# Narrow attention: another order for the preparation of its first two batches

## The diff under test

In the masked stages (integer, boolean) both batches' keys are projected, split, stored and spread first, ahead of the first gathered rows; both batches' masks go ahead of the gathers on GpSimd. The second batch's queries are projected between the second and the third group of batch 0's pass 1, where its keys were; after the last group no projection is left. Queries and keys are spread by separate calls and have semaphores of their own for each buffer. In the causal stage both the keys and the queries of batch 1 stand between the second and the third group. The gather of batch b+2, which GpSimd issued after the masks of batch b, is issued after the masks of batch b+1 (batch 2's after the normalisation of batch 1). In the steps, SyncE waits on both halves of the spread instead of one, and keeps the order of the DMAs.

```diff
     def first_maxima(self, g, qt):
 
 
-        n = 2 + 2 * g + qt + (1 if g >= 2 else 0)
+        if self.kind == "causal":
+            n = 2 + 2 * g + qt + (2 if g >= 2 else 0)
+        else:
+            n = 3 + 2 * g + qt + (1 if g >= 2 else 0)
         return n, n % 2
+
+    def first_uses(self, w, b):
+
+        if self.kind == "causal":
+            return {(1, 0): 0, (0, 0): 1, (1, 1): 6, (0, 1): 7}[w, b]
+        return {(1, 0): 0, (1, 1): 1, (0, 0): 2, (0, 1): 7}[w, b]
...
@@ -1684,25 +1693,33 @@
         pe.wait_ge(*self.m.zeroed(1))
         pe.wait_ge(*self.weights_loaded(48))
         pe.wait_ge(*self.heads_taken(2))
+        def project(w, b):
+            n = self.first_uses(w, b)
+            if w:
+                self.t_keys(pe, b, b, n % 2, n, b)
+            else:
+                self.t_queries(pe, b, n % 2, n, b)
+
         if self.kind == "causal":
             self.t_xnt(pe, 0, 0)
-            self.t_keys(pe, 0, 0, 0, 0, 0)
+            project(1, 0)
         else:
-            self.t_keys(pe, 0, 0, 0, 0, 0)
+            project(1, 0)
+            project(1, 1)
             self.t_xnt(pe, 0, 0)
         for drained in (self.free[1], self.probs_drained, self.mixed_drained):
             pe.wait_ge(*drained(0))
-        self.t_queries(pe, 0, 1, 1, 0)
+        project(0, 0)
+        self.t_xnt(pe, 1, 1)
         for g in range(NG):
-            if g == 1:
-                self.t_xnt(pe, 1, 1)
             if g == 2:
-                self.t_keys(pe, 1, 1, 0, 6, 1)
+                if self.kind == "causal":
+                    project(1, 1)
+                project(0, 1)
             for qt in range(TPB):
                 self.t_pass1(pe, 0, 0, self.first_maxima(g, qt), g, qt)
-        self.t_queries(pe, 1, 1, 11, 1)
         self.t_values(pe, 0, 2)
-        self.t_max(pe, 3, 11)
+        self.t_max(pe, 3, 12)
         self.steps(self.k.nc.tensor, lambda b, s: self.t_step(pe, b, s))
         self.t_end(pe)
@@ -1809,26 +1826,31 @@
             dve.wait_ge(*self.before.x_written)
         dve.wait_ge(*self.weights_loaded(48))
         order.wait()
+        def split(w, b):
+            nth = 2 * b + 2 - w if self.kind == "causal" else 1 + b + 2 * (1 - w)
+            self.v_split(dve, w, self.first_uses(w, b) % 2, nth)
+
+        if self.kind != "causal":
+            split(1, 0)
+            split(1, 1)
         self.v_fetch(dve, order, 0, 0)
         self.v_stats(dve, order, 0)
+        self.v_scale(dve, 0)
+        self.v_fetch(dve, order, 1, 1)
         if self.kind == "causal":
-            self.v_scale(dve, 0)
-            self.v_split(dve, 1, 0, 1)
-        else:
-            self.v_split(dve, 1, 0, 1)
-            self.v_scale(dve, 0)
+            split(1, 0)
+        split(0, 0)
+        self.v_stats(dve, order, 1)
         dve.wait_ge(*self.misc_full(1))
-        self.v_fetch(dve, order, 1, 1)
-        self.v_stats(dve, order, 1)
-        self.v_split(dve, 0, 1, 2)
         self.v_scale(dve, 1)
         for g in range(NG):
             if g == 2:
-                self.v_split(dve, 1, 0, 3)
+                if self.kind == "causal":
+                    split(1, 1)
+                split(0, 1)
             for qt in range(TPB):
                 self.v_max(dve, self.first_maxima(g, qt), g, qt)
         self.v_max_t(dve, 0, 3)
-        self.v_split(dve, 0, 1, 4)
         self.v_step(dve, order, 0, 0)
         with k.nc.vector.Fori(0, (B - 4) // 2) as i, order.turns(i, (B - 4) // 2, 10 if self.fed else 6):
             for n in range(2):
...
@@ -1924,16 +1946,21 @@
         act.wait_ge(*self.weights_loaded(48))
         if self.biased:
             act.wait_ge(*self.biases_loaded(32 * (1 + GH)))
+        def split(w, b):
+            n = self.first_uses(w, b)
+            self.s_split(act, w, n % 2, n, b)
+
+        if self.kind != "causal":
+            split(1, 0)
+            split(1, 1)
+        self.s_xnt(act, 0, 0)
         if self.kind == "causal":
-            self.s_xnt(act, 0, 0)
-            self.s_split(act, 1, 0, 0, 0)
-        else:
-            self.s_split(act, 1, 0, 0, 0)
-            self.s_xnt(act, 0, 0)
-        self.s_split(act, 0, 1, 1, 0)
+            split(1, 0)
+        split(0, 0)
         self.s_xnt(act, 1, 1)
-        self.s_split(act, 1, 0, 6, 1)
-        self.s_split(act, 0, 1, 11, 1)
+        if self.kind == "causal":
+            split(1, 1)
+        split(0, 1)
         self.s_values(act, 0, 2)
         self.steps(nc.scalar, lambda b, s: self.s_step(act, b, s))
...
@@ -1950,13 +1977,15 @@
     def g_fed(self, pool, order):
 
         for b in range(2):
+            self.g_masks(pool, b, b, self.scores_full(0), self.probs_full(0))
+        for b in range(2):
             self.fed.gpsimd_gather(pool, b)
         for b in range(B):
             self.k.ln_pool(pool, order, TPB, self.stats, self.rstd, b + 1)
-            self.g_masks(pool, b, b % 2, self.scores_full(Step(b - 2).scores if b > 1 else 0),
-                         self.probs_full(16 * (b - 1) if b > 1 else 0))
-            if b + 2 < B:
-                self.fed.gpsimd_gather(pool, b + 2)
+            if b > 1:
+                self.g_masks(pool, b, b % 2, self.scores_full(Step(b - 2).scores), self.probs_full(16 * (b - 1)))
+            if 0 < b < B - 1:
+                self.fed.gpsimd_gather(pool, b + 1)
 
@@ -2007,20 +2036,22 @@
             sp.dma_start(rows.rearrange("j r n -> r j n"), self.m.terms[i * Q32:(i + 1) * Q32, which].bitcast(F32))\
                 .then_inc(self.stored[which].sem, 16)
 
-    def d_spread(self, sp, s, h):
+    def d_spread(self, sp, s, h, which):
 
         g = slice(2 * h, 2 * h + 2)
-        sp.dma_start(self.m.q[:, s, g, :].bitcast(F32),
-                     self.m.rows_q[s].rearrange("i j (d g) n -> (i j d) g n", g=NG)[:, g, :]).then_inc(self.spread[h].sem, 16)
+        if which == 0:
+            sp.dma_start(self.m.q[:, s, g, :].bitcast(F32),
+                         self.m.rows_q[s].rearrange("i j (d g) n -> (i j d) g n", g=NG)[:, g, :])\
+                .then_inc(self.spread[s][h].sem, 16)
+            return
         for i in range(GH):
             sp.dma_start(self.m.k_own[i * Q32 + HD:(i + 1) * Q32, s, g, i, :].bitcast(F32),
                          self.m.rows_k[s, i].rearrange("j (d g) n -> (j d) g n", g=NG)[:, g, :])\
-                .then_inc(self.spread[h].sem, 16)
-
-    def d_stored(self, sp, b):
-        for which in range(2):
-            sp.wait_ge(*self.stored[which](64 * (b + 1)))
-            apart(sp, self.k)
+                .then_inc(self.spread[s][h].sem, 16)
+
+    def d_stored(self, sp, b, which):
+        sp.wait_ge(*self.stored[which](64 * (b + 1)))
+        apart(sp, self.k)
 
@@ -2073,14 +2108,22 @@
         sp.wait_ge(*self.m.zeroed(1))
         for b in range(2):
             self.d_batch(sp, b, b)
+        masked = self.kind != "causal"
+        if masked:
+            for b in range(2):
+                self.d_store(sp, b, 1, self.first_uses(1, b))
+            for b in range(2):
+                self.d_stored(sp, b, 1)
+                for h in range(2):
+                    self.d_spread(sp, b, h, 1)
         for b in range(2):
-            self.d_store(sp, b, 1, 6 * b)
-            self.d_store(sp, b, 0, 11 if b else 1)
-            if b == 1:
-                self.d_max(sp, 0, 3)
-            self.d_stored(sp, b)
-            for h in range(2):
-                self.d_spread(sp, b, h)
+            for w in ([] if masked else [1]) + [0]:
+                self.d_store(sp, b, w, self.first_uses(w, b))
+            for w in ([] if masked else [1]) + [0]:
+                self.d_stored(sp, b, w)
+                for h in range(2):
+                    self.d_spread(sp, b, h, w)
+        self.d_max(sp, 0, 3)
         with k.nc.sync.Fori(0, (B - 2) // 2) as i:
             for s in range(2):
                 self.d_step(sp, 2 * i + s, s)
```

More of the change, by code:

```diff
@@ L1429, in __init__ @@
         self.stored = [c(f"attn_rows_stored{n}", 64 * B) for n in "qk"]
-        self.spread = [c(f"attn_rows_spread{h}", 80 * B) for h in range(2)]
+        self.spread = [[c(f"attn_rows_spread{b}{h}", 40 * B) for h in range(2)] for b in range(2)]
         self.max_spread = c("attn_max_spread", 16 * B)
@@ L1475, in t_pass1 @@
         if g % 2 == 0 and qt == 0:
-            pe.wait_ge(*self.spread[g // 2](80 * (b + 1)))
+            pe.wait_ge(*self.spread[s][g // 2](40 * (b - s) + 80))
         if g == 0 and qt == 0:
@@ L2039, in d_step @@
             self.d_batch(sp, b + 2, s)
-            sp.wait_ge(*self.spread[1](80 * (b + 1)))
-            apart(sp, self.k)
+            for h in range(2):
+                sp.wait_ge(*self.spread[s][h](40 * (b - s) + 80))
+                apart(sp, self.k)
             self.d_store(sp, s, 1, st.keys)
             self.d_store(sp, s, 0, st.queries)
-            self.d_stored(sp, b + 2)
+            for w in (1, 0):
+                self.d_stored(sp, b + 2, w)
             sp.wait_ge(*self.probs_full(16 * b + 8))
```

(24 more changed lines are left out.)

## The computation

```python
def _L1_xattn_ref(query, key, value, mask, w_q, w_k, w_v, w_o):
    Q = jnp.einsum('bsd,ed->bse', query, w_q).reshape(b, s, H, DK).transpose(0, 2, 1, 3)   # H = 16, DK = 8
    K = jnp.einsum('bsd,ed->bse', key, w_k).reshape(b, s, H, DK).transpose(0, 2, 1, 3)
    V = ...
    scores = jnp.einsum('bhqd,bhkd->bhqk', Q, K) / scale
    scores = jnp.where(mask[:, None, :, :] == 0, jnp.float32(-1000000000.0), scores)
    attn = jax.nn.softmax(scores, axis=-1)
    out = jnp.einsum('bhqk,bhkd->bhqd', attn, V)
    ...
x = x + jnp.tanh(g_ffn[0]) * _L0_ffn_ref(_layernorm(x), ...)              # sparse experts
x = x + jnp.tanh(g_xattn[1]) * _L1_xattn_ref(_layernorm(x, axis=-1), ctx_1024, ctx_1024, mask_BxSxS2_ik1, ...)
...
x = x + jnp.tanh(g_xattn[3]) * _L3_xattn_ref(_layernorm(x, axis=-1), ctx_1024, ctx_1024, mask_Bx1xSxS2_bk1, ...)
```

## The kernel as it stood

| | |
|---|---|
| time, median of 3 | 1769.44 us (1768.47 to 1772.93) |
| profiled execution: its time, its span | 1764.15 us, 1762.3 us |
| busy share of the span: PE, DVE, ACT, POOL | 78%, 48%, 40%, 21% |
| mean granted TensorE clock | 0.906 of full |
| chain that ended last, by engine | PE 47%, DVE 15%, issue 14%, ACT 14%, DMA 4%, POOL 3%, SPq 2% |
| DVE reduction of scores to maxima, L1730 | x192, 214.8 us busy, mean 1131 ns |
| PE idle before the masks' matmul of pass 1, L1497 | 38.6 us, of which 36.4 released by DMA attn_k_own<-attn_rows_k |

### Its profile

One profiled execution on the slowest core, in us unless ns is written; L12 is line 12 of the kernel. 1 busy time (PEld: TensorE's weight loads), 2 busy tenths in 40 slices (PEclk: granted clock), 3 DMA queues, 4 the chain that ended last, 5 costly groups with the idle time before them and its releaser, 6 DMA issues.

```text
span 1762.3 us, 29997 instructions
## 1 busy us (share of the span) xinstructions
PE 1375.6 (78%) x9690; PEld 1017.9 (58%) x9690; DVE 837.2 (48%) x2160; ACT 701.7 (40%) x1711; POOL 363.7 (21%) x389
## 2 busy tenths in 40 slices
PE   1559749999779999999999769659999469995880
PEld 0449726666456666666666559525666236664770
DVE  5452146664445555555455442235554335545542
ACT  0114305555246766666666314214444224452110
POOL 1335343330100000000000035322220100001646
PEclk9869969999889999999999769869999779996895
DMA  3325533430200000000010035432321033320462
GB/s 117 90 64 165 136 103 96 114 105 28 87 1 4 4 0 3 3 0 3 3 53 11 24 97 158 105 87 81 90 80 41 22 89 90 85 69 25 137 140 70
DMA packets 107528, 118.14 MB, mean 67 GB/s; under 512 B 17444, under 2 KB 85048, under 8 KB 106792
## 3 DMA queue, kind: packets, MB, share of 16 engines
q1 hardware_dynamic: 81176, 92.51, 17.6%
q0 software_dynamic: 7488, 15.35, 4.0%
q10 hardware_dynamic: 18768, 9.05, 1.7%
HBM read 84.08 MB, written 33.46 MB: 67 GB/s over the span
## 4 chain that ended last, share of the span: by engine, by line
PE 47%; DVE 15%; issue 14%; ACT 14%; DMA 4%; POOL 3%; SPq 2%; DVEq 1%; ACTq 0%; POOLq 0%
ACT shared L2357 7%; PE scores L701 6%; PE probs_ps L713 5%; ACT attn_work L2380 4%; PE probs_ps L1517 3%; PE probs_ps L1520 3%; PE mixed L1533 3%; PE scores L1497 3%; PE scores L1499 3%; DVE shared L2303 2%; PE scores L2190 2%; PE misc L2230 2%; DVE attn_neg_max L1730 2%; DVE wide_neg_max L2292 2%; PE misc L2176 1%
## 5 line engine op out<-in xcount | busy, mean ns | idle before, releaser
L1730 DVE TENSOR_REDUCE attn_neg_max<-scores 128x4 f32<-128x1024 f32 (+1 forms) x192 | 214.8, 1131 | 200.2 <-PE scores L1499 136.4
L1855 ACT ACTIVATE shared<-probs_ps 128x512 f32<-128x512 f32 (+1 forms) x384 | 196.0, 562 | 148.2 <-PE probs_ps L1520 145.6
L2357 ACT ACTIVATE shared<-scores,wide_neg_max 128x384 f32<-128x384 f32 x256 | 151.8, 593 | 162.1 <-DVE wide_neg_max L2292 115.8
L1520 PE MATMUL probs_ps<-attn_q,attn_k_own 128*128 128x256 f32 (+1 forms) x768 | 194.6, 364 | 0.0
L231 POOL TENSOR_SCALAR ln_var<-ln_mv 128x2 f32<-128x2 f32 (+2 forms) x41 | 9.4, 230 | 792.3 <-DVE ln_mv L223 770.2
L1100 POOL DMA_INDIRECT w_up<-moe_table_x,table_lists x138 | 132.6, 961 | 146.2 <-issue 70.6
L2292 DVE TENSOR_REDUCE wide_neg_max<-scores 128x1 f32<-128x384 f32 x256 | 130.6, 551 | 51.0 <-PE scores L2193 50.2
L1520 PEld LDWEIGHTS probs_ps<-attn_q,attn_k_own 128*128 128x128 f32 x768 | 145.4, 197 | 12.1
L701 PE MATMUL scores<-xnt_stage,w_up 128*128 128x256 f32 x552 | 136.1, 391 | 3.3 <-DVE xnt_stage L916 2.1
L1499 PE MATMUL scores<-attn_k_own,attn_q 128*128 128x512 f32 x256 | 136.6, 601 | 0.0
L1497 PE MATMUL scores<-attn_mask,ident_bf 128*128 128x512 bf16 x256 | 103.2, 403 | 38.6 <-DMA attn_k_own<-attn_rows_k 36.4
(11 more groups left out here) (274 smaller groups left out, 2337.6 us busy)
## 6 DMA issues: line engine op xcount, KB each, us to landing
w_up<-in_l_up SPq DMA_DIRECT2D x69, 256.0 KB, 2.5
attn_q<-attn_rows_q SPq DMA_DIRECT2D x48, 256.0 KB
attn_rows_k<-attn_work SPq DMA_DIRECT2D x96, 96.0 KB, 1.9
attn_rows_q<-attn_work SPq DMA_DIRECT2D x96, 96.0 KB, 1.9
attn_k_own<-attn_rows_k SPq DMA_DIRECT2D x192, 48.0 KB
moe_table_y<-w_up ACTq DMA_DIRECT2D x69, 128.0 KB
w_down<-in_l_down SPq DMA_DIRECT2D x2, 2048.0 KB, 7.9
attn_work<-in_l_mask SPq DMA_DIRECT2D x8, 512.0 KB, 4.2
```

Source lines behind the costliest of these rows:

```text
L1520: ins = nc.tensor.matmul(heads[:, i, seen], self.m.k_own[:, s, g, 2 * pair + i, kt * P:(kt + 1) * P], self.m.q[:, s, g, seen], start=False ...
L1730: nc.vector.tensor_reduce(self.m.neg_max[:, qt, :, g], scores, AX.X, ALU.max, negate=True).then_inc(self.scores_drained.sem, 1)
L1855: nc.scalar.activation(out, scores, ACT.Exp, scale=float(1 / np.sqrt(HD))).then_inc(self.probs_drained.sem, 1)
L2357: nc.scalar.activation(self.probs[:, p % 2, n, :], k.scores[:, n, 0:S + MEM], ACT.Exp, bias=self.neg_max[:, p % 2, n:n + 1], accum_out=sel ...
```

## On the chip

Run time stayed within half a per cent, up by 0.30%.

| | before | after |
|---|---|---|
| time, median of 19 runs | 1769.08 us (1766.21 to 1774.41) | 1774.58 us (1768.55 to 1781.71) |
| ratio after / before, 95% interval | | 1.0030 (1.0017 to 1.0043) |
| profiled execution, span | 1762.3 us | 1772.5 us |
| PE idle before the masks' matmul of pass 1 | 38.6 us (L1497) | 10.7 us (L1506) |
| POOL and DMA in the chain that ended last | 3%, 4% | 6%, 6% |

The kernel is slower by 0.3%, where about 1% faster was forecast. The profiled pair differs by 10.2 us, which lies within the spread of single runs; the medians carry the comparison, and the traces are compared stage by stage.

The account below looks back on a forecast made before the run. Where the change acts, a round trip was taken as the limit, not arithmetic or bandwidth. Gains of 10.4 + 10.4 + 3 + 2 less 8 were summed to about 17.5 us: 1752 us, range 1744 to 1763.

Parts of the forecast that it names:

- loses about 1.6 us in each of five steps, 8 us: Integer steps: the last gather, now for its own step, lands at 291.1 us, after VectorE's 289.64; costs 8 us.
- no loss: Boolean steps: the late gather, 1209.69 plus 2.45 us, still lands just ahead of VectorE's addition at 1212.44, costing nothing.
- The round trips: Stage beginnings: TensorE waits less for spread keys and queries, saving 10.4 us in integer, 10.4 in boolean, 3 in causal.
- TensorE [...] may stay on its faster clock: 1 us a stage: TensorE, less long idle, may keep its faster clock: 1 us a stage, entered in the sum as 2 us.
- The way to slower: Gathers 2.6 us late in all ten integer and boolean steps, round trips only 7 us shorter each: 1778 us; slower 0.05.

## Afterwards

### Why the prediction was wrong

**The main cause.** The change moved five GpSimd gathers of expert rows in each masked stage from one step ahead to the step that uses them, behind the mask that waits for the end of the step before. Moved alone, in the kernel before, that cost 29.1 us (1801.24 against 1772.12 us). With these gathers put back a step earlier and all else as changed, the kernel took 1748.54 us, 23.6 us less than before. Together that is the 5.5 us by which the changed kernel is slower (1774.58 against 1769.08 us).

**The step that failed: integer "loses about 1.6 us in each of five steps, 8 us", and none in boolean.** The mechanism was right, its size was not. With the late gather four integer steps took 116.66 us, with the early one 95.7, so 5.2 us a step. In the first of them, where a step of 23.78 became one of 28.87 us, the 5.1 us are:

- 1.5 us that the prediction saw: the gather's landing after 2.45 us against the moment at which VectorE is ready. It wrote 1.6; its own rows (issue at 288.69, VectorE's addition at 289.64) give 1.5.
- 1.6 us of flight. The prediction took 2.45 us from gathers that ran ahead of the stage. In the step the same gather took 4.05 us, since SyncE issues a 512 KB mask load in the same microseconds, at 278.12 us against the gather's 279.16. With that load cut to 64 KB the gather landed in 2.44 us, the steps took 27.3 us and the kernel 1764.93 us. The Trainium skill, in "DMA: Bandwidth & Descriptors", section "Issuing engines are not separate DMA queues", says that transfers of all issuing engines end up on the same 16 engines and interleave. The trace agrees: the load that held up GpSimd's gather, 4.05 against 2.44 us, was issued by SyncE.
- 0.3 us from the landing to the start of VectorE's addition.
- 1.6 us of TensorE's clock. TensorE waited 4.27 us for the normalised rows instead of 0.79; behind it the granted clock was 0.51 over 3.5 us, the lower of its two levels (1.2 of 2.4 GHz), and over the step the same 170 matmuls took 24.09 instead of 22.48 us. From the wait's end to the step's end TensorE took 13.6 us instead of 12.0. The prediction had no such term. The Trainium skill describes this in "TensorE: Matmul & The Clock Gate", section "HAM oscillation": a DMA wait in every turn of a loop makes each turn start slow again. The rows agree, with a wait for rows that VectorE normalises late since their gather lands late: clock 0.94 or 0.88 in all four steps, 1.00 in each with the early gather. In the second and the fourth step the matmuls took 25.12 and 24.98 us, so over the four the clock cost 2.0 us a step.

SyncE's timeline in the changed kernel:

```profile
278.12 0.37 SPq L2027 DMA_DIRECT2D attn_work<-in_l_mask  x1
```

TensorE's timeline at the wait, changed kernel and kernel before (in brackets: idle before, and what released it):

```profile
288.33 0.69 PE L1554 MATMUL misc<-ident,xn 128*128 128x128 f32 x2 [4.27 <-DVE xn L243]
```

```profile
294.40 0.44 PE L1545 MATMUL misc<-ident,xn 128*128 128x128 f32 x2 [0.79 <-DVE xn L243]
```

In boolean, "no loss" rested on 0.3 us to spare. The gather took 2.8 to 3.1 us there, the steps 26.9 instead of 26.3 us: about 3 us over five steps. With 5 x 5.2 that makes 29, the measured cost.

**The round trips: right.** For the three beginnings 10.4, 10.4 and 3 us were forecast and 2 us for the clock, about 26 in all; 23.6 us came. (These terms less the 8 us of the gathers make 17.8, not 17.5 us.) By the traces the integer stage gained 9.5 us up to the end of step 0, 8.7 of them up to the second batch's first scores. One of the stores of these queries took SyncE 2.04 us to issue (at 244.33), where the same took 0.43 us before; why, stays open. Boolean, from the first transposition of normalised rows to the end of step 0, fell from 61.4 to 50.5 us. Causal gained about 2.2 us up to the second batch's first scores, not 3: its queries' spread stands behind eight key issues of about 0.4 us, so the first scores came 0.45 us later behind the first store, and the second batch's 2.6 us sooner behind the first.

**"TensorE [...] may stay on its faster clock: 1 us a stage": right in sum, not in each stage.** From the second batch's first scores to the same matmul of step 0, before and after, in integer and then in causal (stretch, its us, busy us of TensorE with its matmuls, its weight loads and three more engines, granted clock, DMA):

```profile
259.74:282.60 22.86, 21.65 (x126) 14.10 (x126) 13.47 (x22) 11.75 (x22) 2.90 (x4) 0.89 0.33 94
...
1436.81:1456.12 19.31, 18.10 (x121) 13.01 (x121) 9.97 (x19) 9.60 (x21) 0.93 (x2) 0.86 0.27 72
```

```profile
251.03:273.06 22.03, 20.87 (x126) 13.59 (x126) 13.46 (x22) 11.74 (x22) 2.88 (x3) 0.93 0.30 82
...
1444.16:1462.32 18.16, 17.16 (x121) 12.33 (x121) 9.98 (x19) 9.65 (x21) 0.93 (x2) 0.91 0.23 58
```

The same matmuls ran at a higher clock, and the stretches are 0.8 and 1.15 us shorter. In boolean only 0.2 us came (25.02 to 24.86 us). The 0.8 us lie within the 9.5 of integer; the 1.15 us come on top of causal's 2.2. What the prediction missed is that the clock falls in the steps behind.

**The way to slower.** The prediction named it, late gathers outweighing the round trips, with 2.6 us in all ten steps and a small gain. The loss came close to that sum, 29 for 26 us, but as 5.2 and 0.6 us, and the gain was larger than in that sketch, so the likeness of the two totals is luck. The chance of 0.05 was far too small, since the time in the flight was taken from another, quieter place of the trace.

### What to carry to other kernels

When a change issues a transfer later, take its flight from the stretch into which it moves, with the other DMAs that start there, and not from a quiet one; and add what the engine that waits pays afterwards at a lower clock. A prefetch that is a whole step early looks idle in the profile, but its slack covers contention and mask work that the chain of waits before the change does not show. Here the two halves of the change were independent within the noise, and the kernel with the new beginning and the old place of the gathers took 1748.54 us.

### What was not expected of the hardware

A wait in which TensorE lost its clock did not always show at once in its matmuls. In the changed kernel with a mask load cut to 64 KB TensorE waited 2.66 us; the next matmuls still ran at full pace, and half pace came 1.4 us later, with the projection at 289.84, as the timeline of TensorE shows (in brackets: idle before):

```profile
288.40 0.44 PE L1554 MATMUL misc<-ident,xn 128*128 128x128 f32 x2 [2.66 <-DVE xn L243]
288.68 0.38 PE L1526 MATMUL probs_ps<-attn_mask,ident_bf 128*128 128x512 bf16 x1
...
289.84 1.07 PE L1561 MATMUL scores<-attn_ctx,attn_w 128*128 128x256 f32 x2
```

In the kernel before the same projection took

```profile
295.81 0.60 PE L1552 MATMUL scores<-attn_ctx,attn_w 128*128 128x256 f32 x2
```

In the changed kernel, behind 4.27 us, the first matmul was already slow (0.64 us for the mask's matmul that took 0.38). The slow stretch was about as long in both: granted clock 0.51 from 288.33 to 291.80 us, and 0.52 from 289.84 to 293.35 us with the small load. So PE time over the step rose by the same 1.6 us in both (24.09 and 24.12 against 22.48), although one wait was 1.6 us shorter; what decides where the slow stretch begins and ends these runs do not show.
